# Per-row variance and a row-sum correction moved from VectorE to GpSimd in a graph-attention kernel

## Chip, cores and metric

The kernel runs on 8 cores of one Trainium2 chip; each core makes 1024 of the 8192 output rows and reads all nodes. The metric is the device time in microseconds of the slowest core. The median before is 201.0 us of three runs (200.93 to 201.64).

## What is computed

The reference normalises each node's row of 256 features, takes its positive part, maps it to a tangent space, multiplies it with a weight matrix, and forms attention over an 8192 x 8192 adjacency matrix:

```
h = maximum(layernorm(x), 0)
theta = clip(h[:, :1], 1 + EPS);  y = h[:, 1:]
logx = arccosh(theta) * y / clip(norm(y), MIN_NORM)
... (W_gcn, expmap0, proj, logmap0, W_att) -> h
e = h @ a_att[:F] + (h @ a_att[F:]).T
att = softmax(where(adj > 0, e, MASK_FILL), axis=1)
h_prime = att @ h
... (elu, proj, logmap0, sigmoid, expmap0)
return x + out
```

What matters here is the small per-node arithmetic: the variance of each row, the norm of its features without the first (the "time") column, an arccosh, and a weight exp(tv) per node. A row of the softmax needs the weight of each node only, so the kernel makes one weight per node, multiplies the node's features with it, and sums over the neighbours on TensorE.

## The kernel before

**Work and stages.** The 8192 nodes are 64 tiles of 128 nodes (one node per partition). Tiles are grouped in 9 chunks: two of 4 tiles (c = 0 and 1), then seven of 8 (c = 2 to 8). Every per-node scalar of a chunk is a [128, 4] or [128, 8] slice of a buffer `s64`: `nsum`, `var`, `hs`, `th`, `gr`, `inv` and others. The program is written per engine with explicit semaphores, and each engine works through its instructions in the written order.

**VectorE** does per tile: `bn` (L803, statistics `st`, six numbers per row), `product` (L817, the dot product with a vector v), `mask` (L826, turns a tile of the adjacency into weights) and `low` (L982, the low half of the split features). Per chunk it runs `chain(c)` (L855 on), some 20 small operations of which each needs the one before it or an answer of ScalarE. `step.settle()` makes VectorE wait for its own last operation. To fill these waits, `chain` calls `next(others)`, which issues one piece of the generator `between(c)` (L985): masks and lows of chunk c - 1, statistics of chunk c + 2, `mean_sums(c + 2)` (L808), `variance(c + 2)` (L842, L843, L847, L850), and products of chunk c + 1, in that order. `chain` calls it 19 times; what is left is issued after the chain. In chunks from c = 3 on, 16 masks and lows use up most of these calls, so the variance comes after the chain; in c = 1 and 2 there are only 8 masks and lows, and the variance comes inside the chain's last operations (L907 to L914); in c = 0 there are none.

Four points of `chain(c)` matter. L862 waits for `roots_ready`, ScalarE's square roots (L462 and L467) of the variance and of the squared norm. L870 subtracts the time column from the row sums `hs`. L896 overwrites the time column with the reciprocal of `r_`. L914 makes the weight `gr`, which releases ScalarE's `high` (L453).

**ScalarE** does per tile the positive part (L442, which also makes the row sums `hs`), the squares (L448) and `high`, and per chunk the logarithms and exponentials of the chain: L462 and L467 (roots, after `var_ready` and `h_squared`, behind the chunk's highs), L472 and L475, L480, L485.

**GpSimd** splits the inverse weights into three bf16 parts per chunk (`mean_parts`, L402 to L405, after `inverse_ready` of L916), and issues the loads of the adjacency: `load_a` (L385, a ring of 32 tile slots, so it waits for TensorE to have used a slot) and `load_b` (L390). Before the change it does nothing else.

**TensorE** multiplies each tile's weighted features with its mask (`tile_a`, L691 and L692) after `low`, and runs a few small steps (`bound_vector`, L674) between tiles. After the last chunk come `mask_b` (L836), `tile_b` (L699) and the row work of the output.

Of the kernel before, what the change touches and what calls it, by code (L numbers as in the profile page):

```python
# [20 lines left out]
ALU = mybir.AluOpType  # L21
# [9 lines left out]
N, D = 8192, 256  # L31
# [8 lines left out]
CHUNKS = ((0, 4), (4, 8)) + tuple((a, a + 8) for a in range(8, TILES, 8))  # L40
# [9 lines left out]
LN_EPS = 1e-5  # L50
# [48 lines left out]
def gnn_kernel(nc, x_nodes, x_rows, adj_a, adj_b, w_gcn, weights, out):  # L99
    with ExitStack() as ctx:  # L100
# [3 lines left out]
        def sem(name):  # L104
            return ctx.enter_context(nc.semaphore(name))
# [11 lines left out]
        st = sb("st", [P, TILES, 6], F32)  # L117
# [78 lines left out]
        part_step = sem("part_step")  # L196
# [4 lines left out]
        v_stats = sem("v_stats")  # L201
        sums_ready = sem("sums_ready")
        var_ready = sem("var_ready")
        h_ready = sem("h_ready")
        h_squared = sem("h_squared")
        hv_ready = sem("hv_ready")
# [95 lines left out]
        def h_chunk(c):  # L302
            a, b = CHUNKS[c]
            return xs[:, a % XRING:(b - 1) % XRING + 1, :]
# [69 lines left out]
        @block.gpsimd  # L374
        def _(pool):
            pool.memset(ident[:, :], 0.0).then_inc(ident_cleared, 1)
            pool.wait_ge(ident_cleared, 1)
            pool.affine_select(out=ident[:, :], in_=ident[:, :], compare_op=ALU.not_equal, fill=1.0, base=0,
                               pattern=[[-1, P]], channel_multiplier=1).then_inc(ident_set, 1)

            def load_a(c):
                a, b = CHUNKS[c]
                after(pool, used_a, b - RING * GA)
                slots = slice(a % (RING * GA), (b - 1) % (RING * GA) + 1)
                pool.dma_start(ring[:, slots, 0:ROWS_A], adj_chunk(c)).then_inc(adj_loaded[c], 16)  # L385

            def load_b(q):
                if q * GB == TILES - WEIGHT_TILES:
                    pool.wait_ge(joined, 2)
                pool.dma_start(adjb[:, q * GB:(q + 1) * GB, :], adjb_group(q)).then_inc(adjb_loaded[q], 16)  # L390

            parting = Chain(pool, part_step)

            def mean_parts(c):

                cs = slice(*CHUNKS[c])
                a, b = CHUNKS[c]
                slots = slice(a % (RING * GA), (b - 1) % (RING * GA) + 1)
                part = [ring[:, slots, ROWS_A + i] for i in range(MEANS)]
                pool.wait_ge(inverse_ready, c + 1)  # L400
                after(pool, used_a, b - RING * GA)
                parting(pool.tensor_copy(part[0], inv[:, cs]))  # L402
                parting(pool.tensor_tensor(inv[:, cs], inv[:, cs], part[0], ALU.subtract))
                parting(pool.tensor_copy(part[1], inv[:, cs]))
                pool.tensor_tensor(part[2], inv[:, cs], part[1], ALU.subtract).then_inc(parts_ready, 1)  # L405

            pool.wait_ge(x_loaded[0], 16)
            for c in range(5):
                load_a(c)
            for c in range(len(CHUNKS)):  # L410
                mean_parts(c)
                if 2 <= c <= 5:
                    load_a(c + 3)
                if c >= 5:
                    for q in range(2 * (c - 5), 2 * (c - 5) + 2):
                        load_b(q)


            pool.wait_ge(flag_ready, 1)
            is_wide = pool.value_load(wide_flag[0:1, 0:1])  # L420
            with pool.If(is_wide != 0):
                pool.wait_ge(fast_done, 1)
                for j in range(RT // BRT):
                    after(pool, block_free, j)
                    rows = slice(j * ROWS_B, (j + 1) * ROWS_B)
                    for c, (a, b) in enumerate(CHUNKS):
                        if j * ROWS_B < ROWS_A:
                            src = adj_chunk(c)[:, :, rows]
                        else:
                            src = adjb_group(a // GB)[:, a % GB:a % GB + b - a, :]  # L430
                        pool.dma_start(adjb[:, a:b, :], src).then_inc(block_loaded, 16)
# [358 lines left out]
        def _(dve):  # L790
            step, stats = Chain(dve, v_step), Chain(dve, v_stats)
# [63 lines left out]
            def chain(c, others):  # L855

                cs = slice(*CHUNKS[c])
# [8 lines left out]
                step.settle()  # L866
                step.go(dve.tensor_tensor(th[:, cs], tmp[:, cs], h_chunk(c)[:, :, 0], ALU.mult))
                step.go(dve.reciprocal(dn[:, cs], dn[:, cs]))

                step.go(dve.tensor_tensor(hs[:, cs], hs[:, cs], h_chunk(c)[:, :, 0], ALU.subtract))  # L870
                next(others, None)
                step.settle()
                step.go(dve.tensor_scalar(th[:, cs], th[:, cs], -1.0, THETA_MIN - 1.0, ALU.add, ALU.max))
# [19 lines left out]
                dve.tensor_tensor(tv[:, cs], r_[:, cs], hv[:, cs], ALU.mult).then_inc(tv_ready, 1)  # L893

                dve.wait_ge(h_squared, b)
                step.go(dve.reciprocal(h_chunk(c)[:, :, 0], r_[:, cs]))  # L896
                next(others, None)
                next(others, None)
# [86 lines left out]
            def between(c):  # L985
# [12 lines left out]
                if c + 2 < len(CHUNKS):  # L998
                    for t in range(*CHUNKS[c + 2]):
                        bn(t)  # L1000
                        yield
                    mean_sums(c + 2)
                    yield from variance(c + 2)
                if c + 1 < len(CHUNKS):
                    for t in range(*CHUNKS[c + 1]):
                        product(t)
# [276 lines left out]
```

## Time and profile before

| what | value |
|---|---|
| median of three runs | 201.0 us (200.93 to 201.64) |
| time of the profiled execution | 201.07 us |
| its span, slowest core (core 7) | 199.5 us (cores 197.2 to 199.5) |
| time outside the span | 1.6 us |
| busy: VectorE, TensorE, ScalarE, GpSimd | 77%, 73%, 61%, 11% of the span |

The span is from the first to the last instruction on the slowest core; all rows below are of core 7. The chunks c = 0 to 8 take the span from 9 us, when the first node rows have landed, to about 130 us; the masks of the last chunk and the second part of the adjacency follow to about 146 us, and the row work to the end. "Busy" counts an engine's own instructions; an engine can be the one that sets the time at less than 100% because its small operations wait for one another.

### The profile page before, as it was taken

What the parts mean: (1) busy time and instruction counts of PE and PEld (TensorE: products, weight loads), DVE (VectorE), ACT (ScalarE), POOL (GpSimd) and SP (SyncE); (2) the same over time, 40 slices, a digit from 0 to 9 for tenths busy, and PEclk for the clock granted to TensorE, in tenths of its full rate; (3) what the DMA queues carried; (4) which work ended last, traced back from release to release, by engine and by line L of the source; (5) the groups of instructions that cost most, each with busy time, mean ns of one, the idle gap of its engine ahead of it and who ended that gap; (6) DMA issues with size and microseconds to landing.
All of it is one profiled execution on the core that took longest, in us unless ns stands there. A gap on an engine that the chain in (4) does not pass through costs nothing.

```text
span 199.5 us, 4387 instructions; the slowest of 8 cores (197.2 to 199.5 us)
## 1 busy us (share of the span) xinstructions
PE 145.3 (73%) x895; PEld 96.8 (49%) x895; DVE 153.3 (77%) x745; ACT 122.4 (61%) x456; POOL 21.8 (11%) x59
## 2 busy tenths in 40 slices
PE   0039259198299999699598897999989999993000
PEld 0038125064156566356354553565668888882000
DVE  0188877999799999999999996999995893175222
ACT  2074599888899589589589587160022376923760
POOL 1070020102101101101403012040000000000000
PEclk9999966958979999999999999999999999999755
DMA  4999999999999999999999999939520000004001
GB/s 120 230 334 191 173 225 268 208 157 227 212 141 247 178 169 263 165 160 166 162 140 170 170 163 171 167 46 175 153 83 2 0 3 0 0 3 163 5 0 58
DMA packets 13215, 28.26 MB, mean 142 GB/s; under 512 B 512, under 2 KB 10752, under 8 KB 12288
## 3 DMA queue, kind: packets, MB, share of 16 engines
q0 software_dynamic: 9488, 16.78, 56.4%
q1 hardware_dynamic: 3408, 10.49, 16.4%
q10 hardware_dynamic: 288, 0.66, 1.5%
q8 instruction: 10, 0.16, 0.3%
q14 instruction: 21, 0.17, 0.3%
HBM read 43.65 MB, written 1.05 MB: 224 GB/s over the span
## 4 chain that ended last, share of the span: by engine, by line
DVE 45%; issue 28%; ACT 15%; DMA 4%; PE 3%; DVEq 2%; ACTq 1%
DVE st L803 6%; DVE adjb L836 5%; DVE g L982 5%; DMA xs<-x_nodes 4%; DVE ring L826 4%; ACT xs L442 4%; ACT g L453 4%; DVE junk_v L817 4%; ACT junk_a L448 2%; DVE xs L1086 2%; DVE xs L1139 1%; PE psum L729 1%; ACT junk_v L586 1%; PE psum L699 1%; DVE xs L1085 1%
## 5 line engine op out<-in xcount | busy, mean ns | idle before, releaser
L691 PE MATMUL psum<-ring,g 128*128 128x512 bf16 x256 | 91.8, 401 | 16.2 <-DVE g L982 10.2
L692 PE MATMUL psum<-ring,g 128*128 128x259 bf16 x256 | 73.5, 287 | 0.0
L691 PEld LDWEIGHTS psum<-ring,g 128*128 128x128 f16 x256 | 27.0, 106 | 50.8 <-issue 25.3
L442 ACT ACTIVATE xs<-xs,s 128x256 f32<-128x256 f32 x64 | 31.7, 496 | 7.2 <-DVE s L808 7.2
L453 ACT ACTIVATE g<-xs,s 128x256 f16<-128x256 f32 x64 | 27.9, 496 | 4.6 <-DVE s L914 4.6
L982 DVE SCALAR_TENSOR_TENSOR g<-xs,s,g 128x256 f16<-128x256 f32 x64 | 30.3, 473 | 0.4 <-ACT g L453 0.4
L803 DVE BATCH_NORM_STATS2 st<-xs 128x6 f32<-128x256 f32 x64 | 23.7, 412 | 7.4 <-DMA xs<-x_nodes 7.4
L699 PE MATMUL psum<-adjb,g 128*128 128x256 bf16 x256 | 29.2, 273 | 0.0
L692 PEld LDWEIGHTS psum<-ring,g 128*128 128x128 f16 x256 | 25.9, 101 | 4.5
L699 PEld LDWEIGHTS psum<-adjb,g 128*128 128x128 f16 x256 | 25.0, 98 | 3.9
L826 DVE TENSOR_SCALAR ring<-ring,s 128x768 bf16<-128x768 bf16 x64 | 26.6, 415 | 0.2 <-DVE sc L977 0.2
L448 ACT ACTIVATE junk_a<-xs 128x255 bf16<-128x255 f32 x64 | 25.7, 402 | 0.0
L817 DVE SCALAR_TENSOR_TENSOR junk_v<-xs,v 128x255 bf16<-128x255 f32 x64 | 23.6, 420 | 0.3 <-issue 0.2
L674 PE MATMUL psum<-e,gram 128*128 128x1 f32 x64 | 8.7, 256 | 5.9 <-DVE e L959 5.9
L554 ACT ACTIVATE xs<-xs,e 128x256 f32<-128x256 f32 x8 | 4.1, 511 | 14.2 <-DVE e L1079 14.2
L836 DVE TENSOR_SCALAR adjb<-adjb,s 128x256 bf16<-128x256 bf16 x64 | 12.8, 273 | 0.0
L674 PEld LDWEIGHTS psum<-e,gram 128*128 128x128 f32 x64 | 8.6, 209 | 7.9 <-issue 7.6
L442 ACT ACTIVATION_READ_ACCUMULATOR xs<-xs,s 128x1 f32 x64 | 12.1, 189 | 0.0
L448 ACT ACTIVATION_READ_ACCUMULATOR junk_a<-xs 128x1 f32 x64 | 12.0, 188 | 0.0
L651 PE MATMUL psum<-adjb 128*128 128x256 f32 x4 | 2.0, 667 | 13.1 <-DVE adjb L931 13.1
L548 ACT ACTIVATE xs<-psum,sc 128x512 f32<-128x512 f32 (+1 forms) x3 | 1.7, 615 | 16.0 <-DVE sc L1058 12.7
L472 ACT ACTIVATE s<-s 128x8 f32<-128x8 f32 (+1 forms) x9 | 1.9, 209 | 14.8 <-DVE s L876 14.8
(143 smaller groups left out, 162.3 us busy)
## 6 DMA issues: line engine op xcount, KB each, us to landing
ring<-adj_a POOLq DMA_DIRECT2D x7, 1536.0 KB, 32.4
xs<-x_nodes SPq DMA_DIRECT2D x7, 1024.0 KB, 10.3
adjb<-adj_b POOLq DMA_DIRECT2D x8, 512.0 KB, 15.1
ring<-adj_a POOLq DMA_DIRECT2D x2, 768.0 KB, 15.5
xs<-x_nodes SPq DMA_DIRECT2D x2, 512.0 KB, 8.8
xs<-x_rows SPq DMA_DIRECT2D x1, 1024.0 KB, 5.4
out_rows<-xs SPq DMA_DIRECT2D x1, 768.0 KB, 3.7
adjb<-weights ACTq DMA_DIRECT2D x1, 384.0 KB, 8.0
```

Of the source, the lines that this page charges most:

```text
L442: act.activation(h_tile(t), h_tile(t), ACT.Relu, bias=nsum[:, t:t + 1], scale=2.0, accum_out=hs[:, t:t + 1]).then_inc(h_ready, 1)
L448: act.activation(junk_a[:, t % 2, 1:D], h_tile(t)[:, 1:D], ACT.Square, accum_out=ny2[:, t:t + 1]).then_inc(h_squared, 1)
L453: act.activation(g[:, t, 0, :], h_tile(t), ACT.Copy, scale=gr[:, t:t + 1]).then_inc(high_ready, 1)
L674: ins = pe.matmul(bound_ps[:, h:h + 1], gram[:, f, h * P:(h + 1) * P], steps[:, i, f:f + 1], start=(f == 0), stop=(f == DH - 1))
L691: pe.matmul(acc_a[h][0], lhs, mask[:, 0:BANK], **flags)
L692: i = pe.matmul(acc_a[h][1], lhs, mask[:, BANK:ROWS_A + MEANS], **flags)
L699: i = pe.matmul(acc_b[h], g[:, t, part, h * P:(h + 1) * P], adjb[:, t, :], start=(t == 0 and part == 0), stop=(t == TILES - 1 and part == 1))
L803: stats.go(dve.bn_stats(st[:, t, :], h_tile(t)))
L817: dve.scalar_tensor_tensor(out=junk_v[:, t % 2, 1:D], in0=h_tile(t)[:, 1:D], scalar=1.0, in1=v[:, 1:D], op0=ALU.mult, op1=ALU.mult, accum_ ...
L826: dve.tensor_scalar(edges, edges, 0.0, beta[:, t:t + 1], ALU.is_gt, ALU.mult).then_inc(mask_ready, 1)
L836: dve.tensor_scalar(adjb[:, t, :], adjb[:, t, :], 0.0, beta[:, t:t + 1], ALU.is_gt, ALU.mult)\
L982: dve.scalar_tensor_tensor(out=g[:, t, 1, :], in0=h_tile(t), scalar=gr[:, t:t + 1], in1=g[:, t, 0, :], op0=ALU.mult, op1=ALU.subtract).the ...
```

## The change

GpSimd gets two new functions. `variance(c)` makes the variance of chunks 2 to 8 from the statistics in five operations: it waits for `v_stats`, and its last operation raises `var_ready`, for which ScalarE's L462 waits. VectorE's own `variance` remains for chunks 0 and 1. `sum_rest(c)` subtracts the time column from the row sums, for all nine chunks, after `h_squared`; it raises the new semaphore `time_ready`, for which VectorE waits before it overwrites the time column. On VectorE the four variance operations of seven chunks and the subtraction of nine chunks are gone. The diff in full:

```diff
+        time_ready = sem("time_ready")
...
+            def variance(c):
+
+                cs = slice(*CHUNKS[c])
+                pool.wait_ge(v_stats, CHUNKS[c][1])
+                pool.tensor_tensor(var[:, cs], st[:, cs, 1], st[:, cs, 4], ALU.subtract).then_inc(part_step, 1)
+                parting.n += 1
+                parting(pool.tensor_tensor(gr[:, cs], st[:, cs, 2], st[:, cs, 5], ALU.add))
+                parting(pool.tensor_tensor(var[:, cs], var[:, cs], var[:, cs], ALU.mult))
+                parting(pool.tensor_scalar(gr[:, cs], gr[:, cs], 4.0 / D, 4.0 * LN_EPS, ALU.mult, ALU.add))
+                pool.tensor_tensor(var[:, cs], gr[:, cs], var[:, cs], ALU.add).then_inc(var_ready, 1)
+
+            def sum_rest(c):
+
+                cs = slice(*CHUNKS[c])
+                pool.wait_ge(h_squared, CHUNKS[c][1])
+                pool.tensor_tensor(hs[:, cs], hs[:, cs], h_chunk(c)[:, :, 0], ALU.subtract).then_inc(time_ready, 1)
...
             for c in range(5):
                 load_a(c)
+            sum_rest(0)
             for c in range(len(CHUNKS)):
                 mean_parts(c)
+                if c + 2 < len(CHUNKS):
+                    variance(c + 2)
+                if c + 1 < len(CHUNKS):
+                    sum_rest(c + 1)
                 if 2 <= c <= 5:
                     load_a(c + 3)
...
-
-                step.go(dve.tensor_tensor(hs[:, cs], hs[:, cs], h_chunk(c)[:, :, 0], ALU.subtract))
                 next(others, None)
...
                 dve.wait_ge(h_squared, b)
+                dve.wait_ge(time_ready, c + 1)
                 step.go(dve.reciprocal(h_chunk(c)[:, :, 0], r_[:, cs]))
...
                     mean_sums(c + 2)
-                    yield from variance(c + 2)
```

The change moves instructions at three places. In the rows, `s` is the buffer of per-node scalars, `st` the statistics, `xs` the node rows, `ring` the masks and the three bf16 parts beside them.

VectorE at the end of a late chunk (c = 3 to 6), before:

```order
L914 TENSOR_TENSOR s<-s 128x8 [waits v_step]
L916 RECIPROCAL s<-s 128x8
L803 BN_STATS st<-xs 128x6 x5
L808 SCALAR_TENSOR_TENSOR s<-st 128x8 [waits v_stats]
L842 TENSOR_TENSOR s<-st 128x8
L843 SCALAR_TENSOR_TENSOR s<-st 128x8
L847 TENSOR_TENSOR s<-s 128x8 [waits v_step]
L850 SCALAR_TENSOR_TENSOR s<-s 128x8 [waits v_step]
L817 SCALAR_TENSOR_TENSOR junk_v,s<-xs,v 128x255 [waits h_ready,hv_ready] x8
```

and now (line numbers of the changed kernel; L831 is L808 before, L840 is L817, L936 is L914):

```order
L936 TENSOR_TENSOR s<-s 128x8 [waits v_step]
L938 RECIPROCAL s<-s 128x8
L826 BN_STATS st<-xs 128x6 x5
L831 SCALAR_TENSOR_TENSOR s<-st 128x8 [waits v_stats]
L840 SCALAR_TENSOR_TENSOR junk_v,s<-xs,v 128x255 [waits h_ready,hv_ready] x8
```

The four variance operations are gone, and the eight products follow mean_sums directly.

VectorE in the last part of chunk c = 1, before (c = 2 reads the same with 128x8 throughout):

```order
L904 TENSOR_SCALAR s<-s 128x4 [waits v_step]
L808 SCALAR_TENSOR_TENSOR s<-st 128x8 [waits v_stats]
L842 TENSOR_TENSOR s<-st 128x8
L843 SCALAR_TENSOR_TENSOR s<-st 128x8
L907 TENSOR_SCALAR s<-s 128x4 [waits v_step]
L847 TENSOR_TENSOR s<-s 128x8 [waits v_step]
L911 TENSOR_TENSOR s<-s 128x4 [waits v_step]
L850 SCALAR_TENSOR_TENSOR s<-s 128x8 [waits v_step]
L817 SCALAR_TENSOR_TENSOR junk_v,s<-xs,v 128x255 [waits h_ready,hv_ready]
L914 TENSOR_TENSOR s<-s 128x4 [waits v_step]
L916 RECIPROCAL s<-s 128x4
L817 SCALAR_TENSOR_TENSOR junk_v,s<-xs,v 128x255 [waits h_ready,hv_ready] x7
```

and now (L926, L929 and L933 are L904, L907 and L911 before):

```order
L926 TENSOR_SCALAR s<-s 128x4 [waits v_step]
L831 SCALAR_TENSOR_TENSOR s<-st 128x8 [waits v_stats]
L840 SCALAR_TENSOR_TENSOR junk_v,s<-xs,v 128x255 [waits h_ready,hv_ready]
L929 TENSOR_SCALAR s<-s 128x4 [waits v_step]
L840 SCALAR_TENSOR_TENSOR junk_v,s<-xs,v 128x255 [waits h_ready,hv_ready]
L933 TENSOR_TENSOR s<-s 128x4 [waits v_step]
L840 SCALAR_TENSOR_TENSOR junk_v,s<-xs,v 128x255 [waits h_ready,hv_ready]
L936 TENSOR_TENSOR s<-s 128x4 [waits v_step]
L938 RECIPROCAL s<-s 128x4
L840 SCALAR_TENSOR_TENSOR junk_v,s<-xs,v 128x255 [waits h_ready,hv_ready] x5
```

Three products have moved ahead of L936, between the chain's last operations, where the variance operations stood; five are left behind it.

GpSimd between the parts of one chunk and the next load of the adjacency, c = 3 and 4, before:

```order
L402 CAST ring<-s 128x8 [waits inverse_ready]
L403 TENSOR_TENSOR s<-s,ring 128x8 [waits part_step]
L404 CAST ring<-s 128x8 [waits part_step]
L405 TENSOR_TENSOR ring<-s,ring 128x8 [waits part_step]
L385 DMA ring<-adj_a 128x8x768 [waits used_a]
```

and now:

```order
L420 CAST ring<-s 128x8 [waits inverse_ready]
L421 TENSOR_TENSOR s<-s,ring 128x8 [waits part_step]
L422 CAST ring<-s 128x8 [waits part_step]
L423 TENSOR_TENSOR ring<-s,ring 128x8 [waits part_step]
L399 TENSOR_TENSOR s<-st 128x8 [waits v_stats]
L401 TENSOR_TENSOR s<-st 128x8
L402 TENSOR_TENSOR s<-s 128x8 [waits part_step]
L403 TENSOR_SCALAR s<-s 128x8 [waits part_step]
L404 TENSOR_TENSOR s<-s 128x8 [waits part_step]
L410 TENSOR_TENSOR s<-s,xs 128x8 [waits h_squared]
L386 DMA ring<-adj_a 128x8x768 [waits used_a]
```

Six operations and two waits, for the statistics of chunk c + 2 and the squares of chunk c + 1, now stand ahead of the load.

## Rows read from the trace of the kernel before

**Rows 1.** Page, the chain that ended last, shares of the span by engine.

```profile
DVE 45%; issue 28%; ACT 15%; DMA 4%; PE 3%; DVEq 2%; ACTq 1%
```

**Rows 2.** Waits: waiting engine and line <- releaser: us in total, times, longest.

```profile
POOL ring L385 <- PE psum L692: 16.1, 3, 6.6
```

**Rows 3.** Timeline of VectorE, late chunk: start, us, line, out<-in, xcount.

```profile
76.49 0.17 DVE L808 SCALAR_TENSOR_TENSOR s<-st 128x8 f32<-128x8 f32 x1
...
77.20 0.17 DVE L850 SCALAR_TENSOR_TENSOR s<-s 128x8 f32<-128x8 f32 x1
77.38 0.42 DVE L817 SCALAR_TENSOR_TENSOR junk_v<-xs,v 128x255 bf16<-128x255 f32 x1
...
80.14 0.41 DVE L826 TENSOR_SCALAR ring<-ring,s 128x768 bf16<-128x768 bf16 x1
...
81.20 0.19 DVE L862 RECIPROCAL s<-s 128x8 f32<-128x8 f32 x1
...
81.94 0.12 DVE L870 TENSOR_TENSOR s<-s,xs 128x8 f32<-128x8 f32 x1
81.97 0.41 DVE L826 TENSOR_SCALAR ring<-ring,s 128x768 bf16<-128x768 bf16 x1
```

**Rows 4.** Timeline of ScalarE, the roots that L862 waits for, in three chunks.

```profile
39.17 0.22 ACT L467 ACTIVATE s<-s 128x16 f32<-128x16 f32 x1
...
52.20 0.22 ACT L467 ACTIVATE s<-s 128x16 f32<-128x16 f32 x1
...
79.17 0.22 ACT L467 ACTIVATE s<-s 128x16 f32<-128x16 f32 x1
```

**Rows 5.** Timeline of VectorE, chunk 1 and the start of chunk 2's chain.

```profile
34.03 0.17 DVE L808 SCALAR_TENSOR_TENSOR s<-st 128x8 f32<-128x8 f32 x1
...
36.12 0.16 DVE L914 TENSOR_TENSOR s<-s 128x4 f32<-128x4 f32 x1
...
38.67 0.41 DVE L826 TENSOR_SCALAR ring<-ring,s 128x768 bf16<-128x768 bf16 x1
...
39.72 0.20 DVE L862 RECIPROCAL s<-s 128x8 f32<-128x8 f32 x1
```

**Rows 6.** Timeline of ScalarE, first high of chunks 1 and 2; in brackets, idle before.

```profile
36.37 0.51 ACT L453 ACTIVATE g<-xs,s 128x256 f16<-128x256 f32 x1 [0.82 <-DVE s L914]
...
47.79 0.51 ACT L453 ACTIVATE g<-xs,s 128x256 f16<-128x256 f32 x1 [0.54 <-DVE s L914]
```

**Rows 7.** Timeline of VectorE, chunk 0, chunk 2 and the next L862.

```profile
21.12 0.17 DVE L808 SCALAR_TENSOR_TENSOR s<-st 128x8 f32<-128x8 f32 x1
...
23.19 0.15 DVE L893 TENSOR_TENSOR s<-s 128x4 f32<-128x4 f32 x1
23.27 0.17 DVE L896 RECIPROCAL xs<-s 128x4 f32<-128x4 f32 x1
...
45.75 0.17 DVE L808 SCALAR_TENSOR_TENSOR s<-st 128x8 f32<-128x8 f32 x1
...
47.53 0.16 DVE L914 TENSOR_TENSOR s<-s 128x8 f32<-128x8 f32 x1
...
52.52 0.20 DVE L862 RECIPROCAL s<-s 128x8 f32<-128x8 f32 x1 [1.02 <-ACT s L467]
```

**Rows 8.** Timeline of GpSimd, first of four operations in chunk 7.

```profile
118.57 0.22 POOL L402 CAST ring<-s 128x8 bf16<-128x8 f32 x1 [11.83 <-PE psum L692]
```

**Rows 9.** Timeline of VectorE, second product of chunk 7's last five and the mask behind.

```profile
118.58 0.45 DVE L817 SCALAR_TENSOR_TENSOR junk_v<-xs,v 128x255 bf16<-128x255 f32 x1
...
120.06 0.41 DVE L826 TENSOR_SCALAR ring<-ring,s 128x768 bf16<-128x768 bf16 x1
```

**Rows 10.** Timeline of VectorE, the mask beside a load issued by GpSimd.

```profile
50.16 0.62 DVE L826 TENSOR_SCALAR ring<-ring,s 128x768 bf16<-128x768 bf16 x1
```

**Rows 11.** Waits of TensorE from 60 to 124 us.

```profile
PE psum L691 <- DVE g L982: 3.7, 4, 1.4
PE psum L674 <- DVE e L959: 3.4, 3, 1.7
```

## The prediction

> **What bounds the kernel now.** I read four views. The chain of waits comes first [rows 1]: 45% of the chain that ended last is VectorE, 15% ScalarE, 3% TensorE, 4% transfers; most of the 28% "issue" are the gaps inside the small dependent operations of the two elementwise engines. So in the middle of the program VectorE is the one to shorten. The list of waits says of the other engines that GpSimd is not short of time: it waits 16.1 us for TensorE to free mask slots [rows 2]. VectorE's timeline inside one late chunk shows it back to back [rows 3]: statistics, four variance operations, eight products from 77.38 to 80.14 (0.345 us each), masks and lows, then L862, which needs ScalarE's roots. ScalarE's timeline says when the roots begin [rows 4]. An L862 that waits starts 0.32 us after its L467 (52.20 to 52.52 [rows 4, 7]). In the late chunk L467 begins at 79.17, so L862 could have started at 79.49; it started at 81.20 because VectorE was not there yet, a slack of 1.7 us. In chunks 0 to 2 it is otherwise: there ScalarE is as late as VectorE, and savings have to be followed through both engines.
>
> **The change, part by part.**
>
> *Late chunks, c = 3 to 6.* The four variance operations stand alone between mean_sums and the first product. L808 starts at 76.49, the product at 77.38: 0.89 us [rows 3]. Afterwards the product follows the L808 kind of instruction directly. No row shows that pair; the nearest is L850 followed by a product, the same two kinds, 77.20 to 77.38 or 0.18, and the least gap in these rows is L870's 0.03 (81.94 to 81.97). I take 0.17; with 0.03 the saving would be 0.14 more. So the variance gives back 0.72 us. L870, the subtraction, holds its follower back by 0.04 at most. 4 chunks x 0.76 = 3.0 us. The roots' slack of 1.7 us [rows 3, 4] covers it, since ScalarE's work hangs on the same L914 and is moved earlier with everything else.
>
> *Chunk 1.* Here the generator reaches the variance inside the chain, so the order changes: products now stand where variance operations stood, between operations that wait for one another. From L808 at 34.03 [rows 5]: product at 34.20, L907 after 0.35 at 34.55, product, L911 at 34.97, product, L914 at 35.40 (each pair a product of 0.345 and a small operation that holds its follower back 0.08, as L893 does L896, 23.19 to 23.27 [rows 7]). It was 36.12: 0.72 us earlier. ScalarE waited 0.82 us for that L914 [rows 6], so its highs and roots come the full 0.72 earlier: L467 at 39.17 - 0.72 = 38.45 [rows 4], and L862 may start at 38.77. VectorE itself is done sooner than that: five products are left after L914 instead of seven, its first mask moves from 38.67 to about 37.3, and it arrives at L862 1.4 us sooner. ScalarE sets it: 39.72 less 38.77 is 0.95 us; the rest becomes a wait.
>
> *Chunk 2.* The same order: from L808 at 45.75, L914 at 45.75 + 0.17 + 3 x 0.345 + 2 x 0.08 = 47.11 against 47.53, 0.42 us, within ScalarE's wait of 0.54 [rows 6, 7]. The next L862 already waits 1.02 us for ScalarE [rows 7], so VectorE's further saving is worth nothing and 0.42 counts. With L870's 0.04: 0.46.
>
> *Chunk 0.* From L808 at 21.12 to L893 at 23.19 [rows 7], four products replace four products and four variance operations, but the first product now delays L881. A wait of VectorE for its own result costs 0.27 (L808 to L850, 0.71, less two steps of 0.08, holds two of them [rows 3]). So L893 comes at 21.12 - 0.04 + 0.17 + 4 x 0.345 + 2 x 0.08 + 0.27 = 23.06, 0.13 us earlier, and ScalarE carries that on.
>
> *Chunks 7 and 8* have no variance left; L870's 0.04 each, 0.1.
>
> Sum: 0.13 + 0.95 + 0.46 + 3.04 + 0.08 = 4.7 us. Behind the last chunk nothing of the change remains, and masks, evictions and row work shift as a whole.
>
> *What GpSimd takes on.* Five operations for each of seven chunks and one for each of nine: 44, of the kind that takes it 0.22 us now [rows 8]. It has idle time for them: it waits for inverse_ready or for TensorE in every chunk. Who waits for the results? var_ready is wanted by ScalarE's root_logs a whole chunk later, some 11 us (L914 at 36.12 and at 47.53 [rows 5, 7]); time_ready by VectorE's second reciprocal, about two thirds of a chunk later. Ten operations at 0.22, doubled for the waits between them, make 4.4 us, so neither wait should show. The wait added to VectorE is satisfied when it is reached and I cost it at nothing; if that cover fell away, every microsecond GpSimd is late would be one of VectorE's. Queued behind the new operations on GpSimd are the adj loads (and, from c = 5, the adjb loads). Three of the adj loads wait up to 6.6 us for TensorE anyway [rows 2], which covers the 2 to 3 us of new work; one does not wait and goes out about 2 us later. No VectorE wait on an adj load stands in the list, so I cost that at nothing too.
>
> *What GpSimd costs VectorE.* In chunk 7 four GpSimd operations from 118.57 [rows 8] fall on four products: from 118.58 to 120.06 they take 1.48 us instead of 4 x 0.345 = 1.38 [rows 3, 9]. That is 0.10 us, or 0.026 for each GpSimd operation. In c = 3 to 6 the new operations start when the statistics are done, exactly when the products start, so six of them fall on products in each: 24 x 0.026 = 0.6 us. In c = 1 and 2 they fall where VectorE now waits for ScalarE. From below this cost is zero; from above, the mask that took 0.62 instead of 0.41 us [rows 3, 10] while GpSimd was issuing a load says 0.21 for each. I take the 0.026, since it is the same kind of GpSimd operation against the same VectorE operation, and keep both ends for the range.
>
> The Trainium skill (SBUF — State Buffer, section "SBUF: two separate sides") speaks against the change: VectorE and GpSimd share a port pair, and a VectorE instruction with two SBUF inputs and a GpSimd one that reads SBUF exclude each other for the whole instruction. By that rule, as an estimate, each of the 24 overlaps would cost a whole GpSimd operation, and nothing of the gain would be left; by the row it is 0.6 us. The chunk-7 rows disagree with the rule in size.
>
> Net: 4.7 - 0.6 = 4.1 us. The profiled execution took 201.07 us, 0.07 above the median of 201.0, so 201.07 - 4.1 = **197.0 us**.
>
> **Rivals.**
>
> *The lock (slower).* Each GpSimd operation stops a VectorE product or low for its whole length, and VectorE's operation stops GpSimd's in turn. Price: in c = 1 to 6, 36 operations x 0.21 = 7.6 us, and then chunks 1 and 2 are no longer hidden behind ScalarE. 4.7 - 7.6 is 2.9 slower: 204.0 us. For it: the one long mask. Against it: 0.026 in chunk 7. It decides from 4.7 / 36 = 0.13 us for each operation. The rule cited above is this mechanism. Chance 0.07.
>
> *A milder form,* since the new operations read with strides (6 floats in the statistics, 256 in the time column) and the old ones did not: 0.1 us on 24 operations is 2.4, gain 2.3, 198.8 us. Chance 0.12.
>
> *TensorE becomes the bound.* From 60 to 124 us it waits 3.7 us for VectorE's lows [rows 11]. Of the sum, 3.1 us fall there, so this idle time shrinks to some 0.6 but does not end. If its granted clock, which is below full speed in places before 60 us, stays low longer, it could eat that. If half of the late savings went so, the gain would be 4.1 - 1.5 = 2.6: 198.5 us. Chance 0.07.
>
> *The wait only moves (no change).* GpSimd is held behind a load that waits for TensorE, so that var_ready or time_ready comes late and L862 or the reciprocal waits as long as was saved. It would take a lateness of several microseconds on top of the 4.4: 201 us. Chance 0.08.
>
> **How the numbers follow.** Forecast 0.66 (the sum without the overlap cost, 196.4, to half as much saving again lost, 198.2). Range: below, the sum without overlap and with the shorter 0.03 gap in six chunks (6 x 0.14 = 0.8), 201.07 - 4.7 - 0.8 = 195.5; above, it takes in the milder overlap and the TensorE case and part of what lies between those and no change: 199.4. About 2 in 10 stay outside, most of it above. This kernel's measurement can tell about 0.5%, 1.0 us, from no change. Faster by more than that: forecast, milder overlap and TensorE, 0.85; within: the moved wait, 0.08; slower: the lock, 0.07.
>
> **What would show it.** Right: in the late chunks the product starts about 0.17 us after L808 and the distance between the L914 of two late chunks falls by about 0.75; the L862 of chunk 2 shows a new wait for ScalarE's roots of some 0.4 us; GpSimd busy rises by about 44 x 0.22 = 10 us. The overlap step shows in the eight products of a late chunk: 2.76 us now, 2.9 expected; 3.4 would be the milder rival, 4 the lock. Wrong: a wait on time_ready before the second reciprocal, L462 waiting for GpSimd, a mask waiting for its adj load, or TensorE without idle time between 60 and 124 us.

## The result, and the profile after

The changed kernel takes 198.3 us (median of 4 runs, 197.96 to 198.48); the kernel before took 200.97 us beside it. The ratio is 0.9852, with a 95% interval of 0.9834 to 0.987: 1.5% faster, where 197.0 us (2.0%) was forecast. 2.7 us of the forecast 4.1 came. The profiled execution took 198.46 us, its span is 196.9 us. In the changed kernel the lines up to L390 are moved by 0 or 1, and VectorE's by 22 or 23: L803, L808, L817, L826, L862, L982 of the rows ahead of the prediction are now L826, L831, L840, L849, L885, L1004; ScalarE's L467 is L490; GpSimd's loads are L386 and L391.

The page of the changed kernel, busy time of the engines and the chain that ended last:

```profile
PE 144.5 (73%) x883; PEld 96.9 (49%) x895; DVE 150.4 (76%) x708; ACT 122.1 (62%) x456; POOL 32.7 (17%) x103
...
DVE 36%; issue 27%; ACT 22%; DMA 5%; PE 4%; DVEq 2%; ACTq 1%
```

VectorE's share of the chain fell from 45% to 36%, ScalarE's rose from 15% to 22% [rows 1]. GpSimd rose from 11% of the span to 17%, as it should by some 10 us. The slowest core is core 4 here, and the rows of this section are of that core unless another is named. VectorE's timeline in two chunks (start, us, line):

```profile
38.09 0.20 DVE L885 RECIPROCAL s<-s 128x8 f32<-128x8 f32 x1 [0.36 <-ACT s L490]
...
60.36 0.17 DVE L831 SCALAR_TENSOR_TENSOR s<-st 128x8 f32<-128x8 f32 x1
60.54 0.43 DVE L840 SCALAR_TENSOR_TENSOR junk_v<-xs,v 128x255 bf16<-128x255 f32 x1
...
63.33 0.41 DVE L849 TENSOR_SCALAR ring<-ring,s 128x768 bf16<-128x768 bf16 x1
```

The first product follows L831 after 0.18 us instead of 0.89 [rows 3]; the eight products run from 60.54 to 63.33, 2.79 us; the first reciprocal of chunk 2's chain now waits 0.36 us for ScalarE. So far it is what was forecast. The GpSimd work beside those products (timeline of GpSimd):

```profile
60.39 0.21 POOL L399 TENSOR_TENSOR s<-st 128x8 f32<-128x8 f32 x1 [0.31 <-DVE st L826]
60.57 0.46 POOL L401 TENSOR_TENSOR s<-st 128x8 f32<-128x8 f32 x1
61.18 0.20 POOL L402 TENSOR_TENSOR s<-s 128x8 f32<-128x8 f32 x1
...
62.04 0.39 POOL L410 TENSOR_TENSOR s<-s,xs 128x8 f32<-128x8 f32 x1
66.68 0.95 POOL L386 DMA_DIRECT2D ring<-adj_a  x1 [4.25 <-PE psum L715]
```

Here it is GpSimd that gives way: L401 and L410 take 0.46 and 0.39 us where the others take 0.2, while the products lose 0.03 us against the 2.76 us of before (2.79 or 2.80 on every core in three of the late chunks). What was not forecast stands a little later, on VectorE, beside the load of the last row:

```profile
66.97 0.15 DVE L981 TENSOR_TENSOR e<-e,sc 128x2 f32<-128x2 f32 x1
67.04 0.75 DVE L849 TENSOR_SCALAR ring<-ring,s 128x768 bf16<-128x768 bf16 x1
```

The mask that starts 0.36 us into the load's issue takes 0.75 us instead of 0.41. On core 4 the load at 78.86 holds a small tensor_scalar (0.56 instead of 0.16) and the one at 94.57 again a mask (0.76).

A second thing appears in chunk 7, an idle stretch that no semaphore explains (timeline of VectorE, idle time in brackets):

```profile
113.94 0.16 DVE L933 TENSOR_TENSOR s<-s 128x8 f32<-128x8 f32 x1
114.32 0.42 DVE L840 SCALAR_TENSOR_TENSOR junk_v<-xs,v 128x255 bf16<-128x255 f32 x1 [0.22 <-issue]
```

TensorE's waits from 60 to 124 us [rows 11] became smaller and did not end:

```profile
PE psum L714 <- DVE g L1004: 2.8, 3, 1.4
PE psum L697 <- DVE e L981: 1.6, 1, 1.6
```

Core 4 does not show everything. On cores 2 and 3 VectorE now waits 0.65 and 0.67 us for TensorE, at the small step L978 that needs the answer of L697; in the kernel before no core has this wait (VectorE, core 3):

```profile
70.47 0.16 DVE L978 TENSOR_SCALAR sc<-psum 128x2 f32<-128x2 f32 x1 [0.67 <-PE psum L697]
```

On core 3 TensorE's granted clock was 0.50, the lower of its two levels (1.2 GHz), from 50 to 58 us, while TensorE was busy for 5.6 of the 8 us; from 58 to 62 us, with TensorE busy throughout, it was 0.62 in the mean. On core 1, where VectorE does not wait, it was 0.57 and then 1.00, the upper level. That the longer stay at the lower level put TensorE behind is read from such rows and was not tested by a run.

### The profile page after: what moved, and what is told of

It is laid out like the page before. It is cut to its first block, busy times and chain, and to the rows that moved or that the text cites. A ratio compares the mean times of both kernels' runs of the same rounds, so it can differ in the third digit from the quotient of the medians.

```text
span 196.9 us, 4414 instructions; the slowest of 8 cores (194.7 to 196.9 us)
## 1 busy us (share of the span) xinstructions
PE 144.5 (73%) x883; PEld 96.9 (49%) x895; DVE 150.4 (76%) x708; ACT 122.1 (62%) x456; POOL 32.7 (17%) x103
## 4 chain that ended last, share of the span: by engine, by line
DVE 36%; issue 27%; ACT 22%; DMA 5%; PE 4%; DVEq 2%; ACTq 1%
ACT g L476 9%; DMA adjb<-weights 5%; DVE adjb L859 5%; DVE g L1004 5%; ACT xs L465 3%; DVE ring L849 3%; ACT junk_a L471 3%; DVE st L826 2%; DVE xs L1107 2%; PE psum L752 1%; DVE xs L1160 1%; DVE junk_v L840 1%; ACT junk_v L609 1%; PE psum L722 1%; PE psum L674 1%
## 5 line engine op out<-in xcount | busy, mean ns | idle before, releaser
L714 PE MATMUL psum<-ring,g 128*128 128x512 bf16 x244 | 89.1, 405 | 14.2 <-DVE g L1004 7.7
L1004 DVE SCALAR_TENSOR_TENSOR g<-xs,s,g 128x256 f16<-128x256 f32 x64 | 30.4, 474 | 0.4 <-ACT g L476 0.4
L826 DVE BATCH_NORM_STATS2 st<-xs 128x6 f32<-128x256 f32 x64 | 23.6, 410 | 6.4 <-DMA xs<-x_nodes 6.4
L849 DVE TENSOR_SCALAR ring<-ring,s 128x768 bf16<-128x768 bf16 x64 | 26.6, 416 | 0.6 <-issue 0.2
L840 DVE SCALAR_TENSOR_TENSOR junk_v<-xs,v 128x255 bf16<-128x255 f32 x64 | 23.8, 418 | 0.7 <-issue 0.4
L420 POOL CAST ring<-s 128x8 bf16<-128x8 f32 (+1 forms) x9 | 2.0, 222 | 68.2 <-DVE s L938 68.2
L697 PE MATMUL psum<-e,gram 128*128 128x1 f32 x64 | 8.7, 257 | 5.3 <-DVE e L981 5.3
L697 PEld LDWEIGHTS psum<-e,gram 128*128 128x128 f32 x64 | 8.7, 210 | 7.0 <-issue 6.7
L386 POOL DMA_DIRECT2D ring<-adj_a x9 | 8.3, 922 | 17.7 <-PE psum L715 10.7
```

The costliest lines, as they stand in the source:

```text
L697: ins = pe.matmul(bound_ps[:, h:h + 1], gram[:, f, h * P:(h + 1) * P], steps[:, i, f:f + 1], start=(f == 0), stop=(f == DH - 1))
L714: pe.matmul(acc_a[h][0], lhs, mask[:, 0:BANK], **flags)
L826: stats.go(dve.bn_stats(st[:, t, :], h_tile(t)))
L840: dve.scalar_tensor_tensor(out=junk_v[:, t % 2, 1:D], in0=h_tile(t)[:, 1:D], scalar=1.0, in1=v[:, 1:D], op0=ALU.mult, op1=ALU.mult, accum_ ...
L849: dve.tensor_scalar(edges, edges, 0.0, beta[:, t:t + 1], ALU.is_gt, ALU.mult).then_inc(mask_ready, 1)
L1004: dve.scalar_tensor_tensor(out=g[:, t, 1, :], in0=h_tile(t), scalar=gr[:, t:t + 1], in1=g[:, t, 0, :], op0=ALU.mult, op1=ALU.subtract).the ...
```

## Experiments

The yardstick is the distance between the starts of the first reciprocals (L885 and its like) of neighbouring chunks. It repeats within 0.05 us from core to core where neither a held operation nor a wait for TensorE falls into a stage. The table gives the mean over eight cores, chunk 0 to 1 first, then the sum of the eight, and the ratio of the time to the kernel before with its interval.

| kernel | 0-1 | 1-2 | 2-3 | 3-4 | 4-5 | 5-6 | 6-7 | 7-8 | sum | ratio |
|---|---|---|---|---|---|---|---|---|---|---|
| before | 8.66 | 12.22 | 12.77 | 14.33 | 14.33 | 14.61 | 14.53 | 12.71 | 104.17 | 1 |
| changed, again | 8.56 | 11.54 | 12.67 | 13.64 | 13.96 | 14.01 | 14.27 | 13.00 | 101.65 | 0.9861 [0.9846, 0.9876] |
| loads behind mean_parts | 8.56 | 11.55 | 12.67 | 13.64 | 13.83 | 13.93 | 14.02 | 13.00 | 101.20 | 0.9831 [0.9812, 0.9849] |
| stream shifted by 24 | 8.55 | 11.38 | 12.32 | 13.63 | 13.63 | 14.20 | 13.91 | 12.77 | 100.41 | 0.9821 [0.9803, 0.984] |
| both | 8.56 | 11.39 | 12.32 | 13.64 | 13.71 | 14.20 | 13.73 | 12.78 | 100.33 | 0.9798 [0.9785, 0.9811] |
| loads, shifted by 86 | 8.67 | 11.29 | 12.66 | 13.99 | 13.79 | 14.17 | 13.77 | 12.68 | 101.02 | 0.9842 [0.9824, 0.9861] |
| loads, shifted by 128 | 8.56 | 11.54 | 12.68 | 13.64 | 13.76 | 13.92 | 14.00 | 12.99 | 101.09 | 0.9843 [0.9816, 0.9871] |
| before, shifted by 24 | 8.66 | 11.92 | 13.12 | 14.41 | 14.54 | 14.79 | 14.51 | 12.71 | 104.67 | 1.0011 [1.0001, 1.0021] |

**The changed kernel again**, as the base of this table.

> The changed kernel as it is, on this chip and in these rounds, as the base for the others: ratio 0.985 to the kernel before, 101.6 to 102.0 us from chunk 0's first reciprocal to chunk 8's, and on every core two or three masks or small tensor_scalars above 0.5 us in chunks 4 to 6.

It took 197.81 us beside 200.66, and the long masks and tensor_scalars are there again, on other cores at other chunks (L894 0.56 us at 77.95 on core 7, masks of 0.69 at 81.03 and 93.27 on core 4).

**Loads moved.** GpSimd issues each load right behind mean_parts, when TensorE has long freed the slots:

```
 mean_parts(c)
+if 3 <= c <= 6:
+    load_a(c + 2)
+if c >= 5:
+    for q in range(2 * (c - 5), 2 * (c - 5) + 2):
+        load_b(q)
...
-if 2 <= c <= 5:
-    load_a(c + 3)
-if c >= 5:
-    for q in range(2 * (c - 5), 2 * (c - 5) + 2):
-        load_b(q)
```

> The changed kernel, with GpSimd's load issues put right behind mean_parts(c): load_a(c + 2) for chunks 3 to 6, then the two load_b of chunks 5 to 8, ahead of the variance. Loads 5 to 8 are issued one chunk later, when used_a is long met, so that each issue lies beside VectorE's statistics and products and not beside its masks. Theory A (the part of the forecast gain that is missing went into masks and small tensor_scalars that stood still while GpSimd issued a load, some 0.3 to 0.38 us a time, and 0.35 us at the first reciprocal of chunk 2): no mask above 0.5 us is left in the chunks with a load, the first reciprocal of chunk 2's chain comes 0.32 us after ScalarE's roots and not 0.67, and the kernel runs at about 197.1 us, 1.0 to 1.3 us under the changed kernel's 198.3. Theory B (GpSimd's new operations hold up the products): nothing of that moves, 198.3. Theory C (another engine, TensorE above all, bounds the end): the stalls go, the time stays at 198.2 or more.

The kernel took 197.12 us, and on none of the eight cores is a mask or small tensor_scalar above 0.5 us left in the chunks. The load now lies beside products, which it doesn't hold up (timelines of GpSimd and of VectorE in this kernel, core 4):

```profile
73.82 0.94 POOL L386 DMA_DIRECT2D ring<-adj_a  x1 [0.26 <-DVE st L826]
```

```profile
73.84 0.17 DVE L831 SCALAR_TENSOR_TENSOR s<-st 128x8 f32<-128x8 f32 x1
74.02 0.42 DVE L840 SCALAR_TENSOR_TENSOR junk_v<-xs,v 128x255 bf16<-128x255 f32 x1
...
74.37 0.42 DVE L840 SCALAR_TENSOR_TENSOR junk_v<-xs,v 128x255 bf16<-128x255 f32 x1
```

But it is worth less than I expected: 0.45 us in the sum of the stages (101.65 to 101.20), 0.6 us by the ratios (0.9861 to 0.9831 of 200.66, intervals that overlap). The stage 2-3 stayed at 12.67, so the late first reciprocal there, which I had put down to a load, has another cause. Theory A explains only part of what was missing; B and C, by which the time would have stayed where it was, do not fit.

The same placement in the kernel before (the edit is the same, in the old loop):

> The kernel before, with the same placement of the load issues behind mean_parts(c) and nothing else changed. Theory A: in the kernel before the issues fell beside operations that they don't stop (the excess of its masks was one of 0.2 to 0.4 us at most, in a wait for ScalarE), so there is little to win: 200.6 to 201.0. A rival: the placement is better in itself, whatever the change did; then it wins about as much here as with the change, 1.0 to 1.3 us, 199.8.

200.6 us, ratio 0.9996 [0.9981, 1.001]: the placement is worth nothing there. The loads became a cost by the change: TensorE's release of the slots starts them (core 7: 68.52, 81.19 and 95.52 us before, 68.81, 80.92 and 93.15 in the changed kernel), and VectorE's chain, which is earlier by another amount, now has tensor_scalars there.

**Loads put on masks**, in the kernel before:

```
+if 3 <= c <= 7:
+    pool.wait_ge(mask_ready, CHUNKS[c][0] + 5)
 if 2 <= c <= 5:
     load_a(c + 3)
```

> The kernel before, with its loads of chunks 3 to 7 (three load_a, six load_b) made to wait for the fifth mask of the chunk, so that each issue starts about 0.4 us ahead of the next mask. Theory A: each such mask takes 0.7 to 0.8 us instead of 0.41, 3 masks by load_a and 4 to 6 more by the pairs of load_b, which makes the kernel before slower by 1.5 to 3 us: 202.5 to 204. Theories B and C: the issue costs VectorE nothing, 201.0, since the transfers still land many us ahead of their use.

That missed: 200.68 us, ratio 0.9999 [0.9986, 1.0013]. The issues began 0.0 to 0.2 us after a mask had started and the next tensor_scalars mostly missed the time that matters; one, in chunk 3's load, was held on every core (0.60 us instead of 0.17), and the stage 4-5 grew from 14.33 to 14.54. A second attempt put a small memset between the wait and the issue:

```
+if c >= 3:
+    pool.wait_ge(mask_ready, CHUNKS[c][0] + 5)
+    pool.memset(pause[:, 8 * c:8 * c + 8], 0.0)
 load_a(c + 3)
```

> The kernel before, with its loads 6 to 8 made to wait for the fifth mask of chunks 3 to 5 and then for one small GpSimd memset, so that they start some 0.25 us later than in the run without the memset, where they fell beside masks without effect. In the traces so far a VectorE tensor_scalar that would start 0.28 to 0.6 us into such an issue stands still until about 0.7 us into it, one that starts before or after is not touched. Theory A in this form: with the memset each of the three issues holds a mask or a small tensor_scalar for 0.3 to 0.4 us, and the kernel before is slower by 0.7 to 1.2 us, ratio 1.0035 to 1.006; its chunks 4 to 6 each show one such operation above 0.5 us. Rival (the long masks of the changed kernel come from something else that happens there, such as GpSimd's new operations): no long mask, ratio 1.000.

That missed too, 200.73 us and 1.0008 [0.9998, 1.0018], since the memset moved the issues by 0.03 us only. Its cores, however, lie on both sides of the edge: one small tensor_scalar is held on six of them and on two it is not. Core 0, GpSimd and VectorE, then core 4:

```profile
69.56 0.92 POOL L386 DMA_DIRECT2D ring<-adj_a  x1 [0.41 <-issue]
```

```profile
69.81 0.63 DVE L890 TENSOR_SCALAR s<-s 128x8 f32<-128x8 f32 x1
```

```profile
69.66 0.91 POOL L386 DMA_DIRECT2D ring<-adj_a  x1 [0.41 <-issue]
```

```profile
69.91 0.17 DVE L890 TENSOR_SCALAR s<-s 128x8 f32<-128x8 f32 x1
```

Same place, same 0.25 us into the issue: one is held for 0.46 us, the other not. The stage 4-5 is 14.56 us on core 0 and 14.33 on core 4, so 0.23 of the 0.46 us reaches the next chunk. Over the eight cores of all fourteen traces, every mask that starts 0.35 to 0.60 us into an issue of `load_a` is late, by 0.35 us at the early end and 0.10 at the late end (72 masks); up to 0.20 and from 0.70 on none is (97 masks). So the hold ends about 0.7 us (0.66 to 0.70) into an issue of 0.95. Of 96 reciprocals inside such issues none was longer than usual, nor was any tensor_tensor or scalar_tensor_tensor. The shorter issues of `load_b` (0.53 to 0.77 us) held none of the 91 masks that start 0.35 us or later into them.

The Trainium skill (SBUF — State Buffer, section "Who interferes with whom") says that tensor_scalar is among the VectorE operations that can take the port pair shared with GpSimd, and that whoever issues first has it while the other stands still. The traces agree in kind, with tensor_scalars held and reciprocals not; they put the hold at a part of the issue and not at the whole.

**The instruction stream shifted.** In both kernels the first unexplained stretches stood at the same count of VectorE instructions (the 38th and the 113th, counted as the expectation below says). So I put 24 instructions more ahead of the program, in the changed kernel, while VectorE waits for its first rows:

```
-dve.memset(ones[:, :], 1.0).then_inc(consts_set, 1)
+for i in range(25):
+    dve.memset(ones[:, 5 * i:5 * i + 5 + 3 * (i == 24)], 1.0).then_inc(consts_set, 1)
-dve.wait_ge(consts_set, 2)
+dve.wait_ge(consts_set, 26)
```

> The changed kernel, with the one memset of ones at VectorE's start cut into 25 memsets of 5 to 8 columns, so that every later VectorE instruction stands 24 places further back in its stream; these memsets run while VectorE waits for the first rows. Theory D (VectorE's unexplained idle stretches of 0.15 to 0.23 us belong to places of the instruction stream, the 38th and the 113th instruction in both kernels with each further wait counted as one, some 400 and 487 later on): the stretches come 24 instructions earlier in the program than in the changed kernel, so the ones before the tenth product (33.9 us) and before the 59th product (114.3 us) are gone from there and stand at other operations; the time changes by 0.4 us at most, either way, as some then fall in waits or out of them. Rival: they belong to the operation that they stand ahead of, or to what another engine does; then they stay at those products.

The stretches left those products, and the time fell by 0.8 us (0.9861 to 0.9821 of 200.66), twice what I had allowed. The stage 2-3 is 12.32 instead of 12.67: the reciprocal there starts 0.32 us after ScalarE's roots, not 0.67, so a stretch had stood behind that wait, in addition to it. First the changed kernel, ScalarE and VectorE, then the kernel with both edits:

```profile
50.09 0.21 ACT L490 ACTIVATE s<-s 128x16 f32<-128x16 f32 x1
```

```profile
50.76 0.20 DVE L885 RECIPROCAL s<-s 128x8 f32<-128x8 f32 x1 [2.30 <-ACT s L490]
```

```profile
49.04 0.21 ACT L490 ACTIVATE s<-s 128x16 f32<-128x16 f32 x1
```

```profile
49.36 0.20 DVE L886 RECIPROCAL s<-s 128x8 f32<-128x8 f32 x1 [1.65 <-ACT s L490]
```

The idle time in brackets is the whole wait; only the distance from the releaser's start shows that the first one is too long. The two edits together:

> The changed kernel with both edits of the last runs: loads issued behind mean_parts(c), and 24 VectorE instructions more ahead of the program. If the two causes of the missing gain are separate (loads that hold VectorE's masks; idle stretches that belong to the place in VectorE's instruction stream), both gains add: from the first reciprocal of chunk 0's chain to that of chunk 8, 99.9 to 100.4 us (101.6 to 102.0 in the changed kernel, 104.1 to 104.3 before), a ratio of 0.977 to 0.981 to the kernel before, 196.2 us where before takes 200.65. If they are one cause seen twice, it stays where the shifted stream alone was, 0.982.

196.69 us, 0.9798 [0.9785, 0.9811], sum 100.33: this version beats both kernels, and the time lies in the range stated for two separate costs. But the gains do not add in the stages. Together they are 1.32 us (101.65 to 100.33), where 0.45 for the loads and 1.24 for the shift would make 1.69; on top of the shift the moved loads give only 0.08. The shift moves VectorE's masks against the loads as well: with the shift alone each core has one tensor_scalar above 0.5 us in stage 6-7 (0.56 to 0.72 us) and only three cores have one more. The moved loads take 0.18 us off that stage. On two cores, stage 4-5 of this run has the wait for TensorE again (14.05 and 13.90 us, 13.63 or less on the other six). So there are two mechanisms, but the price of one depends on the other. The product of chunk 7 follows at once there (VectorE, core 4):

```profile
111.95 0.17 DVE L934 TENSOR_TENSOR s<-s 128x8 f32<-128x8 f32 x1
112.03 0.42 DVE L841 SCALAR_TENSOR_TENSOR junk_v<-xs,v 128x255 bf16<-128x255 f32 x1
```

The kernel before with the same 24 memsets (no other edit):

> The kernel before, with 24 more VectorE instructions ahead of the program and nothing else changed. Place-in-the-stream theory: its own idle stretches (0.16 at about 15 us, 0.22 at 33, 0.23 at 96) move to other operations; by what falls into waits the time moves by up to 0.5 us either way, 200.2 to 201.1, and the stage lengths change in two or three chunks by 0.15 to 0.35 us. Rival: the added instructions help in some other way, whatever the program; then the kernel before gains the 0.9 us that the changed kernel gained, 199.8.

200.9 us, 1.0011 [1.0001, 1.0021]; its stages move by -0.30, +0.35, +0.08, +0.21 and +0.18 us. A shift is no help in itself: it deals the stretches anew, and with them which masks fall beside a load (on cores 0, 2 and 4 a mask or a small tensor_scalar is held in stage 5-6, which takes 14.91 to 15.02 us there and 14.68 to 14.70 on the others). To find the period I tried 86, the distance of the stretches in counted instructions, with the loads moved (ones cut into 87 memsets):

> The changed kernel with the loads behind mean_parts(c), and 86 more VectorE instructions ahead of the program instead of 24. Counted with further waits and accumulator reads as instructions of their own, the unexplained idle stretches of the traces so far stand near the 39th, 125th, 211th, 297th, 468th and 553rd VectorE instruction, some 86 apart. If they come at such regular places of the stream, a shift by 86 puts them back on the same operations: the stage lengths are those of the run with the loads alone (12.67 before chunk 3's first reciprocal, 13.93, 14.02, 12.98 after it), a ratio of 0.983. Rival (added instructions ahead help in themselves, or the start of the program is what they change): the stage lengths of the run with both edits (12.32, 14.2, 13.73, 12.78), ratio 0.980.

Neither came: the stages 0-1, 1-2 and 3-4 fit neither row. But the stretches were all found again, 56 to 58 counted instructions earlier in the program, as 24 had moved them 15 to 17. A memset is one instruction of the stream, a counted operation more than one; both shifts give 128. So, with 127 more memsets of ones and one more of wj, again with the loads moved:

> The changed kernel with the loads behind mean_parts(c), and 128 more VectorE instructions ahead of the program. In the runs so far 24 added memsets moved the unexplained idle stretches only 15 to 17 counted instructions earlier in the program (from the 211th, 381st and 466th to the 194th, 366th and 451st), and 86 moved them 56 to 58 earlier; 85.3 counted instructions between two stretches then stand for 24 x 85.3 / 16 = 128 or 86 x 85.3 / 57 = 129 of the stream's own, since a memset is one and a counted operation with what belongs to it more than one. Theory D in this form (a stretch of idle time at every 128th instruction of the stream): a shift by 128 puts each stretch back on the operation on which it stood with no shift, so the stage lengths between the first reciprocals are those of the run with the loads alone: 8.56, 11.54, 12.67, 13.64, 13.65 to 13.9, 13.93, 14.02, 12.98, ratio 0.983. Rival (no period, or another one): other stage lengths, in at least three of these eight by 0.1 us or more.

All eight stages came back, seven within 0.02 us of the kernel with the loads alone and the eighth (4-5) within 0.07, and the stretch is back on its product (VectorE, core 4):

```profile
113.38 0.16 DVE L935 TENSOR_TENSOR s<-s 128x8 f32<-128x8 f32 x1
113.76 0.42 DVE L842 SCALAR_TENSOR_TENSOR junk_v<-xs,v 128x255 bf16<-128x255 f32 x1 [0.22 <-issue]
```

The traces show the period directly when all of VectorE's records are counted, waits for semaphores included. On all cores of all fourteen traces, each idle stretch of 0.14 us or more between 12 and 130 us that no semaphore explains stands behind 59 records or a multiple of 128 more, give or take two: 59, 187 and 699 in the kernel before, 59, 187, 443, 699 and 827 in the changed kernel, 571 with both edits, 315, 443 and 955 with the shift by 86, 315, 571, 827 and 955 with the shift by 128. The late reciprocal at 50.76 us above is the one behind 315. At the other places no idle row shows.

**The change in halves.** The variance alone (sum_rest and its wait taken out, the subtraction back on VectorE):

```
-sum_rest(0)
...
-dve.wait_ge(time_ready, c + 1)
...
+step.go(dve.tensor_tensor(hs[:, cs], hs[:, cs], h_chunk(c)[:, :, 0], ALU.subtract))
```

> Only the variance goes to GpSimd; the subtraction from the row sums stays on VectorE. By the forecast's working the subtraction is worth 0.04 us in each of nine chunks, 0.3 us in all, so this kernel should take 0.3 us more than the whole change, ratio 0.986 to 0.987. Rival (the subtraction's semaphore and overlap cost as much as it gives): the same as the whole change or better, 0.985 or less.

198.1 us, 0.9875 [0.9861, 0.989], 0.3 us above the whole change, as expected; the two intervals overlap, and the stages differ by 0.13 us in the sum (101.78 against 101.65). The subtraction alone (the variance back in VectorE's generator):

```
-if c + 2 < len(CHUNKS):
-    variance(c + 2)
...
+yield from variance(c + 2)
```

> Only the subtraction from the row sums goes to GpSimd; the variance stays on VectorE. By the forecast's working it is worth 0.04 us in each of nine chunks, 0.3 us in all, with places in the instruction stream moved by one to nine: 200.2 to 200.7 where before takes 200.65, ratio 0.998 to 1.000. Rival (the subtraction was the larger part of the gain, since the operation behind it had to wait): stage lengths of chunks 4 to 6 fall by 0.3 us or more, ratio 0.993 or less.

200.53 us, 0.9993 [0.9982, 1.0004], and stages 3-4 to 5-6 of 14.34, 14.34 and 14.61 as before. Nearly all of the gain comes from the variance.

## Why the prediction was right and wrong

- *The mechanism on VectorE was right.* VectorE bounds the middle, the four variance operations go from its path, and the product follows after 0.18 us (forecast 0.17). An undisturbed late stage falls from 14.33 to 13.64: 0.69 us, between the 0.76 of the gross sum and the 0.60 that was left of it after the overlap. The size was off: 2.7 us came where 4.1 were forecast.
- *Chunks 1 and 2*, forecast 0.95 and 0.46, gave 0.68 and 0.10 in the changed kernel, but 0.83 and 0.45 with both edits and 0.93 in stage 1-2 with the shift by 86. The path through ScalarE was followed rightly; that the stretches took the rest is read from these shifts.
- *The overlap* was sized too high: 0.03 us for a late chunk (2.79 against 2.76), 0.1 in all and not 0.6. The rule on two SBUF inputs that was set against it (the Trainium skill, SBUF — State Buffer, section "SBUF: two separate sides") shows here in part and on the other engine: beside the products GpSimd's L401 and L410 take 0.46 and 0.39 us, the other four of its six operations about 0.2. The lock and the milder rival fall with it.
- *The step that failed first:* "Queued behind the new operations on GpSimd are the adj loads ... so I cost that at nothing too". I asked only whether a load lands in time; it does. Not asked was what VectorE is doing while GpSimd issues it. The row was on the table, the mask of 0.62 us [rows 10], but I used it as the upper bound for another operation. Price: 0.45 us in the stages, and 0.08 once the stream is shifted.
- *The step that was missing:* removing 37 instructions from VectorE's stream moves every later one against the places where it halts. In the changed kernel three or four of these halts fall on the path (stages 1-2, 2-3, 6-7, 7-8: stage 7-8 is 0.29 us longer than before). Price against the shift by 24: 0.87 us in the stages with the loads moved (101.20 to 100.33), 1.24 without. It is the price of one position against another: the same shift makes the kernel before 0.5 us longer in the stages.
- *The sum.* Of the gross sum, 4.62 us fall into the eight stages (4.66 before rounding, less the 0.04 of chunk 8 that lies behind the last mark). The changed kernel gained 2.5 there (104.17 to 101.65), the moved loads 0.45 more, the shift on top of them 0.87 more: 3.84. Of the 0.78 that is still missing, 0.36 is in stage 5-6, where a stretch stands after the shift (14.20 against 13.93), 0.14 in stage 4-5 with its waits for TensorE, 0.12 in stage 1-2 and 0.11 in stage 7-8 (forecast 0.04 shorter, came out 0.07 longer). By the total time the version with both edits is 0.0202 x 200.66 = 4.05 us faster than before, and 4.1 was forecast. That agreement is partly luck: the 0.6 for the overlap stood in for terms that came out lower, and the position in the stream is the best of those tried with the loads moved; the others give 3.2 to 3.4 us.
- *TensorE* was a rival with a chance of 0.07, and on some cores it came true for one step of stage 4-5. VectorE waits there for L697 by 0.65 and 0.67 us on two cores of the changed kernel (stages of 14.39 and 14.40 us, with no mask held in them), by 0.72 on one core of its second run (14.45) and by 0.63 on one with the loads moved (14.37). TensorE itself still waits 4.4 us from 60 to 124 us on core 4, so it is not the bound throughout.
- *The other rivals.* No wait on time_ready shows, and L485 never waits for GpSimd.
- *Open:* what VectorE does in a stretch is not shown, and neither is why TensorE's clock stays low longer on some cores.

## What to carry to other kernels

Before work goes to GpSimd, look at what else its queue issues and when: a load that started harmlessly beside products can end up beside tensor_scalars when VectorE gets faster, and it is cheap to issue it behind an event that falls in another stage. When instructions are taken out of a tuned stream, a few tenths of a microsecond per stage can move with the position alone; test a small gain at two or three shifts of the stream before it is put down to the edit. Compare stage lengths core by core, as they show 0.02 us where the total time shows 0.3.

## What the runs showed of the hardware that was not expected

- The issue of a 1536 KB load by GpSimd (0.95 us) holds VectorE's tensor_scalars from SBUF to SBUF until some 0.7 us into it, here by 0.1 to 0.46 us, and neither reciprocals nor two-input operations. A 512 KB load's issue held none that began 0.35 us or later into it.
- VectorE stands idle for 0.15 to 0.35 us at places that lie 128 instructions of its stream apart; a wait for another engine does not always hide it (0.67 instead of 0.32 us behind ScalarE's roots). The page's row of one instruction queue of the changed kernel (queue, packets, MB, share):

```profile
q14 instruction: 22, 0.18, 0.3%
```

Its packets are 8 KB each, 0.18 MB in 22. In the changed kernel the next of them starts 3.1 to 5.3 us after each of the five stretches that show as idle time (on core 4 at 118.40 us, after the stretch that ends at 114.32), and on no core does one move during such a stretch. So the transfer of instructions is not what VectorE waits for there; that a stretch is the change from one block of instructions to the next is argued from the period, and not shown.

The Trainium skill (Runtime: NRT & Kernel Launch, section "Instruction fetch mechanics") describes refills of instructions in blocks of 256 instructions, mostly hidden. The runs show a period of 128, and 0.15 to 0.35 us of it in the open.
